# One expert chunk's low part moved into the MLP, and the calls of five engines reordered

**Trace summary.** The page is one execution under the profiler, slowest core; times in us unless marked ns, Lnnn a source line. Parts: engine busy times, 40 slices in busy tenths (PEclk is TensorE's granted clock), DMA queues, the critical chain, the costliest instruction groups (busy, mean ns, idle before and its releaser), DMA issues.

```text
span 78.6 us, 1764 instructions; the slowest of 8 cores (77.2 to 78.6 us)
## 1 busy us (share of the span) xinstructions
PE 72.5 (92%) x633; PEld 61.2 (78%) x633; DVE 50.5 (64%) x133; ACT 47.4 (60%) x117; POOL 35.4 (45%) x46
## 2 busy tenths in 40 slices
PE   3999999999999995999999797999999999999960
PEld 3997686676897864889997555888899798999950
DVE  2002794999859896646767997255459677558660
ACT  6015534639799999998869595744557362442500
POOL 3900002001194999978999993009750930000000
PEclk9999999999999999999999999999999999999999
DMA  0887999923999108336242350000000000000012
GB/s 0 269 119 214 331 288 331 325 90 48 272 254 379 65 0 256 57 145 172 44 140 103 40 227 0 0 8 0 0 0 0 0 0 8 0 0 0 0 43 91
DMA packets 3321, 8.48 MB, mean 108 GB/s; under 512 B 369, under 2 KB 882, under 8 KB 3314
## 3 DMA queue, kind: packets, MB, share of 16 engines
q1 hardware_dynamic: 3314, 8.38, 36.3%
HBM read 8.12 MB, written 0.26 MB: 107 GB/s over the span
## 4 chain that ended last, share of the span: by engine, by line
PE 68%; ACT 9%; DMA 9%; DVE 7%; issue 2%; SPq 2%; POOL 1%; DVEq 0%; POOLq 0%
PE ps L1067 58%; DMA gxf<-in_gxf 9%; PE ps L1311 4%; ACT vblk L343 4%; DVE top L768 3%; DVE w_hi L641 3%; PE ps L1454 3%; ACT dense_hi L343 1%; ACT w_hi L343 1%; PE ps L1213 1%; ACT sm L358 1%; PE ps L1403 1%; POOL rms L997 1%; ACT t_hi L343 1%; DVE y L644 1%
## 5 line engine op out<-in xcount | busy, mean ns | idle before, releaser
L944 POOL TENSOR_TENSOR w_lo<-stage,w_hi 128x1024 fp32r<-128x1024 f32 (+2 forms) x9 | 19.4, 2159 | 0.7 <-ACT w_hi L343 0.7
L1067 PE MATMUL ps<-w_lo 128*128 128x256 f32 x33 | 9.4, 403 | 1.4 <-DVE w_lo L647 1.4
L343 ACT ACTIVATE w_hi<-stage 128x1024 fp32r<-128x1024 f32 (+2 forms) x10 | 8.9, 913 | 0.0
L948 POOL TENSOR_TENSOR rms<-mean_sq,minus_half 128x1 f32<-128x1 f32 x6 | 3.4, 564 | 11.5 <-ACT sm L358 5.9
L1067 PEld LDWEIGHTS ps<-w_lo 128*128 128x128 f32 x33 | 6.5, 257 | 2.2 <-DVE w_lo L647 1.4
L1067 PE MATMUL ps<-w_hi,t_hi 128*128 x18 | 7.6, 420 | 0.0
L1067 PE MATMUL ps<-w_lo,t_hi 128*128 x18 | 6.7, 370 | 0.0
L768 DVE TENSOR_REDUCE top<-ps 128x8 fp32r<-128x512 f32 x8 | 5.1, 684 | 1.2 <-PE ps L1067 1.1
L1067 PE MATMUL ps<-qkv_hi,t_hi 128*128 128x512 f32 (+1 forms) x16 | 5.7, 357 | 0.0
L1067 PE MATMUL ps<-qkv_lo,t_hi 128*128 128x512 f32 (+1 forms) x16 | 5.4, 339 | 0.0
L1067 PE MATMUL ps<-w_hi,h_hi 128*128 x18 | 5.3, 297 | 0.0
(11 more groups left out here) (216 smaller groups left out, 198.3 us busy)
## 6 DMA issues: line engine op xcount, KB each, us to landing
stage<-in_w_gu SPq DMA_DIRECT2D x4, 512.0 KB, 5.8
stage<-in_w_qkv SPq DMA_DIRECT2D x4, 384.0 KB, 8.7
stage<-in_w_down SPq DMA_DIRECT2D x2, 512.0 KB, 3.5
stage<-in_w_gu SPq DMA_DIRECT2D x2, 352.0 KB, 3.4
stage<-in_w_dense SPq DMA_DIRECT2D x1, 512.0 KB, 9.3
xw<-in_xw SPq DMA_DIRECT2D x1, 384.0 KB, 3.5
w_late<-in_w_late SPq DMA_DIRECT2D x1, 384.0 KB, 6.1
gxf<-in_gxf SPq DMA_DIRECT2D x1, 314.0 KB, 6.7
```

The source lines that it names most:

```text
L343: return act.activation(out_, in_, ACT.Copy, scale=scale)
L944: pool.tensor_tensor(lo, raw(n), f32(hi), ALU.subtract).then_inc(w_lo_r[n % RING], 1)
L948: pool.tensor_tensor(rms[:, n, t:t + 1], mean_sq[:, n, t:t + 1], minus_half[:, :], ALU.pow).then_inc(rms_r[n], 1)
L1067: return pe.matmul(o, lhs, rhs, start=start, stop=stop, skip_group_check=True)
```

**Starting point.**

| what | value |
|---|---|
| time, median of 3 runs | 80.65 us (80.61 to 82.79) |
| the profiled execution: its time | 80.68 us |
| its span on the slowest core | 78.6 us (cores: 77.2 to 78.6) |
| busy: TensorE (PE) | 72.5 us, 92% of the span |
| busy: VectorE (DVE) | 50.5 us, 64% |
| busy: ScalarE (ACT) | 47.4 us, 60% |
| busy: GpSimd (POOL) | 35.4 us, 45% |
| granted TensorE clock, slowest core | 0.998 of full speed |

**Computes.**

```python
memory_proj = einsum('bme,de->bmd', memory, W_mem)
attn = softmax(einsum('bnd,bmd->bnm', x, memory_proj) / sqrt(256))
ctx = einsum('bnm,bmd->bnd', attn, memory_proj)
x = rmsnorm(x + sigmoid(concat(x, ctx) @ W_gate + b_gate) * ctx, norm_w)
vm = (types == 1) & (next_types == 1)
q, k, v = split(where(vm, rms(x) @ v_qkv, rms(x) @ l_qkv), 3)        # 16 heads of 16
a = sdpa(rotary(q), rotary(k), v, causal=True)                       # sequences of 64
h = x + where(vm, a @ v_dense, a @ l_dense)
h = h + sdpa(rms(h) @ cq_w, *split(memory @ ckv_w, 2)) @ cdense_w    # 16 heads of 8
mi = rms(h)
v_out = silu(mi @ v_gate) * (mi @ v_up) @ v_down                     # inner width 688
l_out = silu(mi @ l_gate) * (mi @ l_up) @ l_down
out = h + where(vm, v_out, l_out)
```

**Change tried.**

`split_left_lo`, VectorE's low part of chunk 14, moves from between the maxima of the cross attention into the MLP. The chunks from 9 on are loaded in another order (9, 11, 14, 10, 12, 13 in place of 12, 9, 10, 13, 14, 11), and ScalarE and GpSimd split them in other places. GpSimd's `gathers` stand much later. On TensorE and VectorE a few calls change places. No function's body changes.

```diff
@@ -326,12 +326,12 @@
             sp.dma_start(w_late[:, :], a["w_late"]).then_inc(late_in, 16)
             load_chunk(6)
             load_chunk(8)
+            load_chunk(9)
+            load_chunk(11)
+            load_chunk(14)
+            load_chunk(10)
             load_chunk(12)
-            load_chunk(9)
-            load_chunk(10)
             load_chunk(13)
-            load_chunk(14)
-            load_chunk(11)
             for t in range(NT):
                 sp.wait_ge(y_r, t + 1)
                 sp.dma_start(out[t], y[:, t, :]).then_inc(stored, 16)
@@ -549,47 +549,47 @@
             fused_v(1)
             squares_g(0)
             split_ft(1)
+            trig_scale(0)
+            squares_g(1)
             squares_f(1)
-            trig_scale(0)
+            split_chunk(4)
             fill_vblk(0)
-            squares_g(1)
-            split_chunk(7)
             trig_scale(1)
-            split_chunk(4)
             q_out(0)
-            split_chunk(5)
+            split_chunk(6)
             fill_vblk(1)
             q_out(1)
-            split_chunk(6)
+            split_chunk(9)
             probs(0, 0, 0)
             probs(0, 0, 1)
+            probs(1, 0, 0)
             probs_t_out(0, 0)
-            probs(1, 0, 0)
             probs(1, 0, 1)
+            probs_t_out(1, 0)
+            split_chunk(5)
+            split_chunk(11)
+            ctx_t_out(0)
+            split_chunk(7)
+            split_chunk(14)
             split_chunk(8)
-            probs_t_out(1, 0)
-            split_chunk(9)
-            ctx_t_out(0)
-            split_chunk(12)
-            split_chunk(10)
             ctx_t_out(1)
             squares_x2(0)
             x2_t_out(0)
             cv_blocks()
             cq_out(0)
-            split_chunk(13)
-            split_chunk(14)
+            split_chunk(10)
             squares_x2(1)
             x2_t_out(1)
             cq_out(1)
             probs(0, 1, 0)
             probs(0, 1, 1)
             probs_t_out(0, 1)
+            split_chunk(12)
             probs(1, 1, 0)
             probs(1, 1, 1)
-            split_chunk(11)
             cctx_t_out(0)
             probs_t_out(1, 1)
+            split_chunk(13)
             squares_x3(0)
             mlp_high(0)
             cctx_t_out(1)
@@ -603,8 +603,8 @@
             split_h(0, 0)
             tanh_part(1, 0)
             split_h(0, 1)
+            split_h(0, 2)
             tanh_part(1, 1)
-            split_h(0, 2)
             tanh_part(1, 2)
             split_h(1, 0)
             split_h(1, 1)
@@ -614,8 +614,8 @@
             split_h(2, 0)
             tanh_part(2, 2)
             split_h(2, 1)
+            split_h(2, 2)
             few_high()
-            split_h(2, 2)
 
         @block.vector
         def _(dve):
@@ -889,16 +889,15 @@
             probs_t_out(0, 0)
             context(0, 0)
             probs_t_out(1, 0)
+            ck_blocks(0)
             ctx_t_low(0)
+            ck_blocks(1)
             context(1, 0)
             add_dense(0)
             ctx_t_low(1)
-            ck_blocks(0)
-            ck_blocks(1)
             add_dense(1)
             highest(0, 1, 0)
             highest(0, 1, 1)
-            split_left_lo()
             highest(1, 1, 0)
             highest(1, 1, 1)
             probs_t_out(0, 1)
@@ -910,15 +909,16 @@
             add_cross(1)
             mlp(0, 0)
             mlp(0, 1)
+            few_norm_out()
             mlp_low(1)
             mlp_low(2)
             mlp(0, 2)
-            few_norm_out()
             h_low(0, 0)
             mlp(1, 0)
+            split_left_lo()
             h_low(0, 1)
+            h_low(0, 2)
             mlp(1, 1)
-            h_low(0, 2)
             mlp(1, 2)
             h_low(1, 0)
             h_low(1, 1)
@@ -926,11 +926,11 @@
             h_low(1, 2)
             add_many(0)
             mlp(2, 1)
+            h_low(2, 0)
             mlp(2, 2)
-            h_low(2, 0)
             h_low(2, 1)
+            h_low(2, 2)
             few_low()
-            h_low(2, 2)
             add_few(0)
             add_few(1)
             add_many(1)
@@ -1037,29 +1037,29 @@
             few_tokens()
             root(0, 0)
             root_both(0)
+            root_both(1)
+            split_lo(4)
+            residual(0)
+            cross_q_weights()
+            root(0, 1)
+            split_lo(6)
+            residual(1)
+            split_lo(9)
+            split_lo(5)
+            split_lo(7)
+            root(2, 0)
+            split_lo(8)
+            split_lo(10)
             gathers()
-            root_both(1)
-            split_lo(7)
-            residual(0)
-            split_lo(4)
-            cross_q_weights()
-            split_lo(5)
-            split_lo(8)
-            split_lo(9)
-            root(0, 1)
-            residual(1)
-            split_lo(6)
-            root(2, 0)
             root(2, 1)
-            split_lo(10)
             split_lo(13)
             root(3, 0)
             mlp_factors(0)
-            split_lo(11)
             root(3, 1)
             mlp_factors(1)
+            split_lo(11)
+            split_lo(12)
             few_factors()
-            split_lo(12)
 
         @block.tensor
         def _(pe):
@@ -1532,8 +1532,8 @@
             qkv_low(1)
             queries_t(0)
             qkv_values(1)
+            keys_t(1)
             mask(0)
-            keys_t(1)
             scores(0)
             queries_t(1)
             mask(1)
@@ -1544,17 +1544,17 @@
             less_top(1, 0, 0)
             probs_t(0, 0, 1)
             less_top(1, 0, 1)
+            probs_t(1, 0, 0)
             values(0, 0, 0)
             values(0, 0, 1)
-            probs_t(1, 0, 0)
             probs_t(1, 0, 1)
             warm_probs(1, 0)
+            ctx_keys()
+            warm_probs(1, 0)
             context_t(0)
-            warm_probs(1, 0)
             values(1, 0, 0)
             values(1, 0, 1)
             dense(0, 0)
-            ctx_keys()
             dense(0, 1)
             context_t(1)
             ctx_values()
@@ -1576,6 +1576,7 @@
             values(0, 1, 1)
             warm_norm()
             probs_t(1, 1, 0)
+            warm_norm()
             cross_context_t(0)
             probs_t(1, 1, 1)
             cross_dense(0)
@@ -1584,16 +1585,15 @@
             values(1, 1, 1)
             mlp_input_t(0)
             warm_norm()
-            warm_norm()
             scatter_t()
             cross_context_t(1)
             gate_up(0, 0)
             cross_dense(1)
             gate_up(0, 1)
             few_input_t()
+            few_norms()
             mlp_input_t(1)
             gate_up(0, 2)
-            few_norms()
             turn_h(0, 0)
             gate_up(1, 0)
             turn_h(0, 1)
```

**Effect.** Change in run time: -1.6%.

| | before | after |
|---|---|---|
| time, median of 6 runs | 80.68 us | 79.37 us (79.23 to 79.76) |
| ratio to before | | 0.984, 95% interval 0.9815 to 0.9868 |
| the profiled execution: its time | 80.68 us | 79.76 us |
| its span on the slowest core | 78.6 us | 77.7 us (cores: 76.3 to 77.7) |
| busy: PE, DVE, ACT, POOL | 72.5, 50.5, 47.4, 35.4 us | 72.1, 49.1, 47.3, 35.0 us |

The kernel is 1.3 us faster, 1.6%. The work is the same 1764 instructions. These are lines of the page after: the busy tenths of 40 slices for TensorE and VectorE, and the chain that ended last.

What follows compares the result with a forecast made beforehand. The prediction took the kernel as 92% TensorE, but waiting on VectorE in the cross attention, where the change acts first. Its sum was 80.65 - 1.0 - 0.4 + 0.4 = 79.65 us; it predicted 79.7 us, between 78.7 and 80.9.

Steps and rivals of the forecast that it cites:

- The step that failed: Cross attention: with VectorE's low part moved into the MLP, it no longer holds up tile 1's maxima; 1.0 us gained.
- the cross term: Cross attention: tile 1's maxima start near 45.8 us instead of 46.84, once the first half scores are there; 1.0 us gained.
- The projections: Ahead of the cross attention: TensorE's 0.80 us wait for ScalarE's values block shrinks, one weight split fewer ahead; 0.4 us gained.
- What was to pay back: Two possible losses: gathers ahead of the second cross norm's root, 0 us, and the low part in the MLP, 0.4 us.
- The gathers ahead of the second cross norm's root: GpSimd, cross attention: with the gathers and one more chunk ahead, the root ends near 48.1 us, about when needed; 0 lost.
- The MLP was to lose 0.4 us: MLP: the moved low part takes 0.6 to 2.1 us beside GpSimd's last split, against 0.9 us slack; 0.4 us stall.

**Why the prediction held in its time and failed in its cause.**

**The cause of the gain.** The kernel went from 80.68 to 79.37 us, 1.3 us, and 79.7 was predicted. The largest part is 0.76 us in the cross attention. VectorE's low part of the last chunk, a call of 0.69 us by itself, had lasted 2.13 us there, because it began 0.09 us behind a GpSimd split of 1.68 us and had to sit it out, and the maxima of tile 1 stood behind it. With GpSimd made to wait for that call, and no VectorE call moved, it took 0.69 us and the kernel 79.95 us against 80.76. Another 0.55 us is won ahead of the maxima of tile 1 in the self-attention, in two waits that the trace shows before and no longer after: 0.27 us where VectorE's rotary of tile 1 had waited for ScalarE's scaled angles, and 0.28 us where TensorE had waited for ScalarE's values block. No run takes either of these two apart from the rest of the reorder, so they are read from the traces and not shown by an experiment. 0.11 us is lost elsewhere, 0.04 around the cross keys and 0.07 in the MLP. This makes 1.20 us.

**The step that failed.** The prediction booked the cross attention's gain to the move of the low part into the MLP: in the old place the call would have gone on holding up the maxima of tile 1 for its 2.13 us. It named the GpSimd splits beside which the call ran, but not that their own move would cure the wait. The other half of the same diff ends that wait by itself. With everything else changed and the low part put back, the kernel took 79.45 us, ratio 0.984, as with the move. GpSimd's split of chunk 10 had stood behind the second cross norm's root. In the new order it runs straight behind the split of chunk 8, and so ends 2.2 us behind the start of tile 0's maxima and not 2.9. The low part then lasts 1.41 us and ends about when tile 1's cross scores do. Exchanging only that root and that split in the kernel before cut the call to 1.58 us and the time by 0.8% (80.03 us against 80.59). So either cure suffices, and they don't add: on top of the reorder, the move named in the change's title gives 0.04 us in the cross attention, and no difference in time that these runs can tell.

**The size of the cross term.** It was put at 1.0 us, on the estimate that tile 1's maxima could start once the first half of the cross scores was there. In every run without the wait they start 0.73 to 0.74 us behind the start of those scores, that is behind all of their 0.69 us. This leaves 0.70 us with the low part moved alone, and 0.76 in the change.

**The projections.** 0.4 us was counted for TensorE's wait of 0.80 us for the values block of tile 1, because the first maxima would hold TensorE in the same place. This step held: the block is ready 1.0 us earlier, the 0.80 us are gone, TensorE now waits 0.15 to 0.21 us there for the first maxima, and 0.28 us came of it. The 0.27 us that the first maxima themselves start earlier has another source, the rotary's wait for the scaled angles, and the prediction had no term for it. ScalarE takes the squares of tile 1 that these angles need ahead of the values block of tile 0 now, where it had taken them behind.

**What was passed over.** The prediction has no term for the move of the cross keys. By the traces it gains nothing in the change: the stretch from the first dense product to the cross maxima is 0.42 us shorter, as the keys' product no longer stands in it, and the stretch from the self-attention's maxima of tile 1 to that dense product is 0.47 us longer, as it stands there now. Moved alone, the keys gave the same 0.42 us and cost 0.89 us ahead of it, and the kernel took 81.11 us against 80.59, because their product waited for ScalarE's copy of tile 1's turned probabilities and tile 0's transpose waited behind it. With the rest of the change that copy ends 0.84 us ahead of the product. Which of the other moves does most of that was not tried.

**What was to pay back.** The gathers ahead of the second cross norm's root cost nothing that the marks show, as forecast: the root ends at 47.55, the exponentials start at 47.86, and the stretch from the maxima of tile 1 to the first gate-and-up product is 7.02 us before and after. The MLP was to lose 0.4 us by the low part and loses 0.02 in its last stretch, because GpSimd's last split ends at 61.96 and the low part starts at 61.90 on the slowest core. It takes 0.85 us there. 0.05 us more goes ahead of the first transpose, and goes there too with the low part put back. With the low part moved alone it overlaps the last split, takes 1.26 us, and the MLP's last stretch grows by 0.12 us.

So the sum of 1.0 us against 1.3 measured came from two gains put too high (1.0 for 0.76, 0.4 for 0.28), one loss put too high (0.4 for 0.07), and a gain of 0.27 us and a loss of 0.04 not seen. That these errors nearly cancel is luck. The time was inside the range of 78.7 to 80.9 us, but the move to which the largest term was booked is not what this time needed.

**The exclusion itself.** Of a `tensor_tensor` on VectorE the Trainium skill, SBUF — State Buffer, section "Who interferes with whom", says that "with both inputs in SBUF it contends with GpSimd's reads", and that the lock is exclusive and lasts a whole instruction. The traces here agree: 0.69 us alone, 2.13 us behind a split. With that rule in mind, a small VectorE call of 2.13 us beside a pair of splits asks one question, which instruction of the two began first.

**What to carry to other kernels.**

If a small VectorE instruction with both inputs in SBUF is long on the critical path, look at what GpSimd had begun just ahead of it. Its price here is its own time plus what is left of that instruction, less about 0.14 us, and moving either of the two, or one wait, removes it. Before a gain is booked to the most visible move of a large reorder, ask whether the rest of the diff shifts the other engine that this move dodges. Gains that dodge the same wait don't add. And where a change moves work across a mark, a stretch that got shorter is no gain until its neighbour is counted too.

**What the runs showed of the hardware.**

- The wait is inside the recorded duration. The same 64x512 `tensor_tensor` on VectorE shows 0.69 us with GpSimd idle, and 1.27, 1.47, 1.56 and 2.13 us with 0.71, 0.92, 1.01 and 1.59 us of a split left. Its time beyond 0.69 us is what was left less 0.13 to 0.15 us, and no idle time is recorded ahead of it.
- It works both ways, one instruction at a time. GpSimd's 512-column split took 1.72 us behind the low part and 1.26 to 1.27 us clear of it. The 704-column split took 1.68 us where it had begun ahead of the low part, and 1.68 us where it ran clear of it.
- Where the two begin within 0.05 us of each other, either can be the one that waits. In the MLP of the kernel after, the low part took 0.84 to 0.85 us and a 128x1 instruction of GpSimd 0.28 to 0.29 us on three cores; on the other five the low part took 0.69 to 0.74 us and GpSimd's 0.78 to 0.81 us.
- Eight cores of one execution agree within 0.05 us over most stretches of 3 to 16 us. The larger exceptions lie where a chunk landed late, as the 8.56 us of one core against 8.22. So marks on all cores resolve 0.1 us, where the intervals of the times here are 0.2 to 0.3 us wide on each side.
